# A mixture-of-experts kernel: each token's four choices numbered by expert, three of the four results loaded back as their last steps finish

### What is the reference?

```python
x = x + _L0_xattn_ref(_layernorm(x), ctx_1024, Wq, bq, Wk, bk)
...
logits = x @ gate_w.T                                # x: [1024, 256], 16 experts
scores = softmax(logits, axis=-1)
_, indices = lax.top_k(scores, 4)
weights = take_along_axis(scores, indices, axis=1)
dense_w = zeros((T, 16)).at[arange(T)[:, None], indices].add(weights)
def body(acc, params):                               # once for each expert, inner width 176
    w1e, b1e, w2e, b2e, w3e, b3e, gw = params
    h = silu(x @ w1e.T + b1e) * (x @ w3e.T + b3e)
    return acc + gw[:, None] * (h @ w2e.T + b2e), None
y, _ = lax.scan(body, zeros_like(x), (w1, b1, w2, b2, w3, b3, dense_w.T))
z = silu(x @ sw1.T + sb1) * (x @ sw3.T + sb3) @ sw2.T + sb2
return y + z                                         # added to x
```

### What was edited?

The four choices of a token, which were numbered by their score, are numbered by expert: choice 0 is the one with the lowest expert number. For that `rank` counts the chosen experts of each token with a scan and builds the table `hit` anew, and the weights come from the softmax over all 16 experts. `count_ranks`, one matmul in step 22, `last_steps` and `due_steps` find for each of the first three choices the last step in which any token has it, and turn it into a count for each scatter semaphore. SyncE waits for these counts and loads choice 0, then 1, then 2, with one load of 1 MB each, into buffers that the split weights of the first experts and the raw weights held. Only choice 3 is loaded when all steps are through, in eight loads of 128 KB. Choices 0, 1 and 3 are weighted and added by VectorE, choice 2 by TensorE. VectorE adds choices 0 and 1 for all tiles before the first tile of the sum.

```diff
@@ -50,6 +50,7 @@
 GATHERS, EARLY, LATER = 8, 12, 8
+EARLY_RANKS, COUNTED = TOPK - 1, 22
 WARM = 12
...
@@ -92,7 +93,7 @@
         w2 = arena[0:IH, :].rearrange("p (e k d) -> p e k d", e=E, k=2)
-        picked = arena[:, :].rearrange("p (t k d) -> p t k d", t=TT, k=TOPK)
+        picked_last = arena[:, 0:TT * D].rearrange("p (t d) -> p t d", t=TT)
         blocks = sb("blocks", [P, BRING, D])
...
@@ -180,6 +187,10 @@
         e_raw = spare[:, 3 * T + SC * PACK:].rearrange("p (s n) -> p s n", s=WRING)
+        picked = [spare[:, 3 * T + SC * PACK:3 * T + SC * PACK + TT * D]]
+        done_experts = split[:, 0:EARLY_RANKS].rearrange("p e a n -> p (e a n)").bitcast(F32)
+        picked += [done_experts[:, n * TT * D:(n + 1) * TT * D] for n in range(EARLY_RANKS - 1)]
+        picked = [a.rearrange("p (t d) -> p t d", t=TT) for a in picked] + [picked_last]
         xg = sb("xg", [P, RING, D])
...
@@ -194,7 +205,7 @@
-        diag = x.rearrange("p t d -> p (t d)").rearrange("p (t k q) -> p t k q", t=TT, k=2)
+        diag = x.rearrange("p t d -> p (t d)")[:, 0:TT * P].rearrange("p (t q) -> p t q", t=TT)
         dense_t = spare[0:E, 0:T]
...
@@ -299,12 +313,21 @@
             each_tile(tile)
+            by_rank = results.rearrange("(t k p) d -> k p t d", t=TT, k=TOPK)
+            sp.wait_ge(t_w_lo, E)
+            sp.wait_ge(t_up, (TT + 1) * EARLY_RANKS)
+            sp.wait_ge(due_ready, 1)
+            counts = [[sp.value_load(due[0:1, n, r:r + 1], min_val=16, max_val=16 * (TILES // RING + 1)) for n in range(RING)]
+                      for r in range(EARLY_RANKS)]
+            for r in range(EARLY_RANKS):
+                for n in range(RING):
+                    sp.wait_ge(scattered[n], counts[r][n])
+                sp.dma_start(picked[r], by_rank[r]).then_inc(early_in[r], 16)
             for n in range(RING):
                 sp.wait_ge(scattered[n], turn_of(TILES - 1 - (TILES - 1 - n) % RING))
             sp.wait_ge(t_down, TILES)
             for t in range(TT):
-                sp.dma_start(picked[:, t], results[t * TOPK * P:(t + 1) * TOPK * P, :]
-                             .rearrange("(k p) d -> p k d", p=P)).then_inc(picked_in[t], 16)
+                sp.dma_start(picked_last[:, t], results[(t * TOPK + TOPK - 1) * P:(t + 1) * TOPK * P, :]).then_inc(picked_in[t], 16)
             for t in range(TT):
...
@@ -453,8 +476,7 @@
                 act.wait_ge(shift_ready, 1)
-                act.activation(lg_exp[:], lg_exp[:], ACT.Exp)
-                act.activation(weight[:], weight[:], ACT.Exp).then_inc(weight_exp_done, 1)
+                act.activation(lg_exp[:], lg_exp[:], ACT.Exp).then_inc(weight_exp_done, 1)
...
@@ -531,9 +553,7 @@
             for t in range(TT):
-                for c in range(2):
-                    ins = act.activation(diag[:, t, c, :], cb[:, IDENT:IDENT + P], ACT.Copy, scale=weight[:, t, 2 + c:3 + c])
-                ins.then_inc(diag_ready, 1)
+                act.activation(diag[:, t, :], cb[:, IDENT:IDENT + P], ACT.Copy, scale=weight[:, t, 2:3]).then_inc(diag_ready, 1)
...
@@ -619,23 +639,56 @@
-                largest = top8[:, :, 0:1]
-                dve.tensor_tensor(lg_exp[:], lg[:], largest.broadcast_to((P, TT, E)), ALU.subtract)
-                dve.tensor_tensor(weight[:], top8[:, :, 0:TOPK], largest.broadcast_to((P, TT, TOPK)),
+                dve.tensor_tensor(lg_exp[:], lg[:], top8[:, :, 0:1].broadcast_to((P, TT, E)),
                                   ALU.subtract).then_inc(shift_ready, 1)
-            def weights():
+            def weights_by_expert():
                 dve.wait_ge(weight_exp_done, 1)
                 link(dve.reduce_sum(lg_sum[:], lg_exp[:], AX.X))
                 link(dve.reciprocal(lg_sum[:], lg_sum[:]))
-                dve.tensor_tensor(weight[:], weight[:], lg_sum[:].unsqueeze(2).broadcast_to((P, TT, TOPK)),
-                                  ALU.mult).then_inc(weight_ready, 1)
-            def weights_by_expert():
-                dve.wait_ge(weight_ready, 1)
-                link(dve.tensor_tensor(hit[:], hit[:], weight[:].unsqueeze(3).broadcast_to((P, TT, TOPK, E)), ALU.mult))
-                dve.reduce_sum(lg_exp[:], hit[:].rearrange("p t k e -> p t e k"), AX.X).then_inc(dense_ready, 1)
+                link(dve.tensor_tensor(lg_exp[:], lg_exp[:], lg_sum[:].unsqueeze(2).broadcast_to((P, TT, E)), ALU.mult))
+                link(dve.tensor_tensor(lg_exp[:], lg_exp[:], chosen[:], ALU.mult))
+            def weights_by_rank():
+                link(dve.tensor_tensor(hit[:], hit[:], lg_exp[:].unsqueeze(2).broadcast_to((P, TT, TOPK, E)), ALU.mult))
+                dve.reduce_sum(weight[:], hit[:], AX.X).then_inc(weight_ready, 1)
+            def rank():
+                dve.wait_ge(chosen_ready, B)
+                ones = sums[:, 1, :]
+                flat = chosen[:].rearrange("p t e -> p (t e)")
+                link(dve.tensor_tensor_scan(nth[:].rearrange("p t e -> p (t e)"), ones, flat, -2.0 * CH - 2, ALU.mult, ALU.add))
+                link(dve.scalar_tensor_tensor(nth[:].rearrange("p t e -> p (t e)"), flat, 2.0 * CH + 1,
+                                              nth[:].rearrange("p t e -> p (t e)"), ALU.mult, ALU.add))
+                shape = (P, TT, TOPK, E)
+                link(dve.tensor_tensor(
+                    hit[:], nth[:].unsqueeze(2).broadcast_to(shape),
+                    cb[:, PAIR:ROW].bitcast(BF16).rearrange("p (t k) -> p t k", t=TT).unsqueeze(3).broadcast_to(shape),
+                    ALU.is_equal))
+            def count_ranks():
+                with nc.allow_low_precision(reason="sums of at most eight ones: exact"):
+                    dve.reduce_sum(any_hit[:], hit[:].rearrange("p t k e -> p k e t"), AX.X).then_inc(ranks_ready, 1)
+            def last_steps(par):
+                counted = bank[0:1, DOWN + par, D:D + TOPK * E].rearrange("p (k e) -> p k e", k=TOPK)
+                link(dve.scalar_tensor_tensor(last_step[:], counted, 0.0,
+                                              step_n[0:1].unsqueeze(1).broadcast_to((1, TOPK, E)), ALU.is_gt, ALU.mult))
+            def due_steps():
+                link(dve.tensor_reduce(last_of[:], last_step[:], AX.X, ALU.max))
+                link(dve.tensor_scalar(last_of[:], last_of[:], float(RING), None, ALU.max))
+                for n in range(RING):
+                    ins = dve.tensor_scalar(due_i[:, n], last_of[:], float(RING - 1 - n), None, ALU.add)
+                link(ins)
+                dve.tensor_scalar(due[:], due_i[:], RING.bit_length() - 1, 4, ALU.arith_shift_right,
+                                  ALU.logical_shift_left).then_inc(due_ready, 1)
...
@@ -789,6 +842,8 @@
                     dve.wait_ge(scattered[slot], turn_of(j) - 16)
+                if j == COUNTED:
+                    last_steps(par)
                 dve.tensor_copy(result[:, slot, :], bank[:, DOWN + par, 0:D]).then_inc(t_result, 1)
...
@@ -804,8 +859,13 @@
                     add_base(3)
-                if j == TILES // 2:
+                if j == COUNTED - 3:
+                    count_ranks()
+                if j == COUNTED + 2:
                     weights_by_expert()
+                    due_steps()
+                if j == COUNTED + 3:
+                    weights_by_rank()
                 if j > 0:
...
@@ -863,6 +923,7 @@
             step(2, 0)
+            rank()
             place()
...
@@ -885,7 +946,6 @@
             goal_table()
-            weights()
             low_x(0, 0)
...
@@ -893,24 +953,33 @@
-            def finish(t):
+            dve.wait_ge(weight_ready, 1)
+            for r in range(2):
+                dve.wait_ge(early_in[r], 16)
+                if r > 0:
+                    dve.wait_ge(first_added, TT)
+                for t in range(TT):
+                    dve.scalar_tensor_tensor(x1[:, t, :], picked[r][:, t, :], weight[:, t, r:r + 1], x1[:, t, :],
+                                             ALU.mult, ALU.add).then_inc((first_added, second_added)[r], 1)
+            def add_sums(t):
                 dve.wait_ge(weighted, t + 1)
                 dve.wait_ge(second_added, t + 1)
                 dve.tensor_tensor(x1[:, t, :], bank[:, 2 + t % SUMS, 0:D], x1[:, t, :],
-                                  ALU.add).then_inc(y_done, 1)
+                                  ALU.add).then_inc(sums_ready, 1)
+            def finish(t):
+                dve.wait_ge(picked_in[t], 16)
+                dve.wait_ge(sums_ready, t + 1)
+                dve.scalar_tensor_tensor(x1[:, t, :], picked[TOPK - 1][:, t, :], weight[:, t, TOPK - 1:TOPK], x1[:, t, :],
+                                         ALU.mult, ALU.add).then_inc(y_done, 1)
             for t in range(TT):
-                if t == TT - 1:
+                add_sums(t)
+                if t > 0:
                     finish(t - 1)
-                dve.wait_ge(picked_in[t], 16)
-                dve.scalar_tensor_tensor(x1[:, t, :], picked[:, t, 0, :], weight[:, t, 0:1], x1[:, t, :],
```

(41 more changed lines are left out.)

### Where does the old version spend its time?

The page is one execution under the profiler, slowest core; times in us unless marked ns, Lnnn a source line. Parts: engine busy times, 40 slices in busy tenths (PEclk is TensorE's granted clock), DMA queues, the critical chain, the costliest instruction groups (busy, mean ns, idle before and its releaser), DMA issues.

```text
span 212.0 us, 4145 instructions
## 1 busy us (share of the span) xinstructions
PE 197.2 (93%) x1077; PEld 165.5 (78%) x1077; DVE 140.1 (66%) x414; ACT 87.2 (41%) x232; POOL 91.0 (43%) x103
## 2 busy tenths in 40 slices
PE   6988989999996999999999999999999999995785
PEld 4466867788974888999999999779999999974652
DVE  0599999779987267888865555754555555530584
ACT  2156674601142365666644434334434334329000
POOL 0241431000057756777767777764333444351000
PEclk9999999999999599999999999999999999998599
DMA  6970021767415887989823444443222222113996
GB/s 222 375 303 0 5 99 49 185 142 172 99 31 169 252 259 221 274 253 293 300 72 105 155 132 128 124 167 117 92 101 95 78 76 72 39 41 101 358 348 211
DMA packets 21544, 33.46 MB, mean 158 GB/s; under 512 B 3248, under 2 KB 16568, under 8 KB 21435
## 3 DMA queue, kind: packets, MB, share of 16 engines
q1 hardware_dynamic: 17443, 23.86, 36.7%
q0 software_dynamic: 3792, 8.40, 12.7%
q10 hardware_dynamic: 288, 0.93, 1.1%
HBM read 20.72 MB, written 8.26 MB: 137 GB/s over the span
## 4 chain that ended last, share of the span: by engine, by line
PE 73%; DVE 11%; DMA 9%; issue 2%; SPq 2%; POOL 1%; POOLq 0%
PE bank L1149 22%; PE bank L1170 18%; PE bank L971 5%; PE bank L1134 5%; PE bank L1159 5%; DMA arena<-results 4%; PE bank L995 4%; PE bank L1141 4%; DMA ca<-const_a 2%; PE bank L926 2%; PE bank L1212 2%; DVE arena L578 1%; PE bank L1013 1%; DMA blocks<-rows,fetch_i 1%; DVE stats L550 1%
## 5 line engine op out<-in xcount | busy, mean ns | idle before, releaser
L364 POOL DMA_INDIRECT results<-spare,goal_i x47 | 48.0, 1022 | 41.4 <-DVE spare L792 34.6
L1170 PE MATMUL bank<-arena,spare 88*128 x188 | 48.3, 380 | 0.0
L1149 PE MATMUL bank<-split,xg_hi 128*128 x188 | 46.4, 329 | 1.6 <-issue 1.6
L357 POOL DMA_INDIRECT blocks<-rows,fetch_i x32 | 32.9, 1028 | 34.7 <-DVE fetch_i L699 25.2
L1149 PEld LDWEIGHTS bank<-split,xg_hi 128*128 128x128 f32 x188 | 33.4, 192 | 2.6 <-issue 2.6
L1170 PEld LDWEIGHTS bank<-arena,spare 88*128 88x128 f32 x188 | 32.0, 190 | 2.7 <-issue 0.2
L774 DVE TENSOR_TENSOR spare<-bank,spare 128x176 f32<-128x176 f32 x47 | 16.1, 342 | 25.7 <-ACT spare L509 24.6
L1149 PE MATMUL bank<-split,xg_lo 128*128 x94 | 30.6, 326 | 0.0
L509 ACT ACTIVATE spare<-bank 128x176 f32<-128x176 f32 x47 | 14.9, 317 | 38.2 <-PE bank L1149 38.1
L504 ACT CAST xg_hi<-bank 128x256 fp32r<-128x256 f32 x47 | 17.5, 372 | 31.1 <-PE bank L1134 30.5
L792 DVE COPY spare<-bank 128x256 f32<-128x256 f32 x47 | 19.8, 422 | 13.4 <-PE bank L1170 13.4
(11 more groups left out here) (156 smaller groups left out, 268.5 us busy)
## 6 DMA issues: line engine op xcount, KB each, us to landing
xg<-blocks SPq DMA_DIRECT2D x47, 128.0 KB, 2.6
spare<-w_in SPq DMA_DIRECT2D x16, 352.0 KB, 4.9
arena<-results SPq DMA_DIRECT2D x8, 512.0 KB, 7.5
arena<-w_in SPq DMA_DIRECT2D x1, 2816.0 KB
spare<-wpack SPq DMA_DIRECT2D x3, 385.0 KB, 7.6
blocks<-xr SPq DMA_DIRECT2D x4, 256.0 KB, 6.5
rows<-blocks SPq DMA_DIRECT2D x4, 256.0 KB, 2.2
out_rows<-x SPq DMA_DIRECT2D x8, 128.0 KB, 4.0
```

What stands on the lines that cost most here:

```text
L357: pool.indirect_dma_start(out=blocks[:, t % BRING, :], out_offset=None, in_=rows[:, :], in_offset=bass.IndirectOffsetOnAxis(ap=fetch_i[:, ...
L364: pool.indirect_dma_start(out=results[:, :], out_offset=bass.IndirectOffsetOnAxis(ap=goal_i[:, j:j + 1], axis=0), in_=result[:, slot, :], ...
L1149: ins = pe.matmul(dst, a[:, par, half, :], split[:, bass.ds(e, 1), w, cols].rearrange("p a n -> p (a n)"), start=False, stop=half == KD - ...
L1170: ins = pe.matmul(dst, e_ht[:, par, half, :], w2[:, bass.ds(e, 1), half, :].rearrange("p a n -> p (a n)"), start=half == 0, stop=half == 1)
```

### What were the times without the change?

| | before |
|---|---|
| median of 3 runs | 212.64 us (211.98 to 212.94) |
| the profiled execution's own time | 213.8 us |
| its span | 212.0 us |
| PE (TensorE) busy | 197.2 us, 93% of the span |
| DVE (VectorE) busy | 140.1 us, 66% |
| ACT (ScalarE) busy | 87.2 us, 41% |
| POOL (GpSimd) busy | 91.0 us, 43% |

### What was expected?

Steps were taken as bound by TensorE, the end as paced by 4 MB of loads. Saving 4.5 us there, less 1.2 for routing and 0.4 for stalls, gained 2.9 us: 209.7 us, between 207.2 and 212.6.

### Did it help?

New time over old: 1.0195, so slower.

| | before | after |
|---|---|---|
| median (10 runs each) | 212.33 us (210.35 to 214.64) | 216.03 us (214.68 to 217.6) |
| ratio | | 1.0195, 95% interval 1.0148 to 1.0242 |
| span of the profiled execution | 212.0 us | 214.8 us |
| end of the last result copy to the end of the span | 190.19 to 212.0: 21.8 us | 190.41 to 214.8: 24.4 us |

The change makes the kernel slower. Ratios leave out the slower runs of a kernel (6 of 11 of the kernel before, where the numbering alone was timed over more rounds), so they can differ from the ratio of the medians.

A forecast was written before the change was run, and what follows sets the result against it.

The forecast's parts named there:

- a lower clock: End of the kernel, after TensorE's wait: allowance of 0.6 us, putting the last sum at 205.3 us instead of 204.7.
- Moving 3 MB of loads off the end: End of the kernel: 3 of 4 MB of loads leave it, last sum at 205.3 instead of 209.86 us, saving 4.5 us.
- When choice 2 lands: Before TensorE's sums: choice 2 complete a step or three before the end, its 1 MB load landing near 195.5 us.
- VectorE's share: End of the kernel: 32 additions from 190.2 us, 13.6 us in all, done at 203.8 us.
- TensorE's share: End of the kernel: 16 passes at 0.32 us and 12 bias passes at 0.26, 8.3 us; two VectorE additions follow, 204.7 us.
- the strongest way to a slower kernel: Choice 2 lands at 198, sums at half clock, steps stall over 1 us: 213.5 us; slower had chance 0.08.
- The routing chain: VectorE ahead of the first gather: renumbering adds a scan, a small instruction and a 128x512 one, 1.2 us in all.
- Stalls in the steps: Steps 19 to 25: count and weights add more VectorE work than they take from step 23, charged 0.4 us.

### Why was the prediction wrong?

I forecast 209.7 us, a gain of 2.9 us (1.4%); the kernel took 216.03 us, 3.7 us or 2.0% more than before. The step that failed is the time of TensorE's weighted sums at the end: forecast 8.3 us and 0.6 us for a lower clock, measured 15.9 us.

**The main cause.** At the end TensorE runs at half clock, 1.2 instead of 2.4 GHz, for the whole of the weighted sums, and these are the last chain. It computes two kinds of products there: weighings, in which a diagonal matrix weights choice 2, and bias products, whose weights fill only 32 rows. After two bias products it waits 2.4 us for the load of choice 2, the granted clock falls to 0.50 at about 194.3 us, before the load lands at 195.4, and then it stays there for 16 us, although one product follows the other. Eight weighings and six bias products at 1.15 us each, less a little for the last two weighings, end at 211.3. With nothing changed but TensorE's order (six bias products ahead of the wait, as in the kernel before) the kernel took 208.78 us instead of 216.03. With the changed order kept and five more products, whose result is not used, in the wait it took 209.65 us, and the same products took 0.63 us each. Against the kernel before in the same rounds these are ratios of 0.9874 and 0.9933 instead of 1.0195, so 6.8 and 5.6 us; behind the last result copy the profiles show 16.5 and 18.9 us instead of 24.4. So some 5.5 us or more of the time are this clock, more than the change lost. The mean granted clock of the changed kernel was 0.932 to 0.943 in all twelve executions, that of the two others 0.960 to 0.984 in fourteen.

**Moving 3 MB of loads off the end.** Right in kind, and worth at least the 4.5 us that were forecast, once the clock is out of the way. With TensorE's order put back, the stretch from the last result copy to the end took 16.5 us, where it was 21.8 before: 5.3 us less. The ratios give more: the kernel with only the numbering by expert took 1.0175 times the kernel before, the complete change with TensorE's order put back 0.9874 times, so 3.0% or 6.4 us, with wide intervals on both. As made, with 1.0195, the early loading gained nothing.

**When choice 2 lands.** Forecast near 195.5 us, measured 195.4. The number was right partly by luck. Choice 2 was complete with the fifth scatter from the end, begun at 184.06 us, and not one to three steps before the last. But the loads of choices 0 and 1, 1 MB each, had been issued by then, and this scatter landed 5.62 us after GpSimd began it, where the last scatter of the kernel before took 3.43.

**VectorE's share.** Sixteen additions for choices 0 and 1 took 6.6 us (190.34 to 196.94), forecast 7.2; that chain was never the limit.

**TensorE's share: the step that failed.** The sum had 28 passes (two to a product) in 8.3 us, at 0.32 and 0.26 us, which were the means of the kernel before. Measured were 15.9 us, 0.57 a pass. Those means belonged to another order: there all but two bias products ran ahead of the wait, mostly at full clock, and behind it twelve weighings stood in a row, broken only by short waits for loads, and had the clock back at about 201 us, 4 us after they began. The change alternates single weighings with single bias products of 32 rows; with products of 128 rows in the same places, in one run, the kernel took 209.56 us, and the clock was back after 5 us. Whether the few rows or the gaps between unlike products hold the clock down is open. I had allowed 0.6 us for a lower clock. Half clock through the sums stood in my forecast only as one of three parts of the strongest way to a slower kernel, a sum of 213.5 us; of the three only this one came, and it was enough. Slower had a chance of 8 in 100.

The Trainium skill, "TensorE: Matmul & The Clock Gate", section "What's actually happening", describes the lower rate as the resting state, which activity lifts. The two levels are what the rows show, and the weighings that stood in a row did lift it, within 4 to 5 us. An unbroken row of instructions, though, was not enough: 16 us of them here did not. The same page, section "HAM oscillation — how this bites in real kernels", tells of short stretches of products that start slow again after each wait for a DMA; this case's wait of 2.4 us did the same, with the difference that the cost did not end with the start.

**The routing chain.** I had put 1.2 us for the three new instructions; they took 1.5 (45.87 to 47.37 us). But the first gather's table came 2.0 us later. TensorE, which waits for tables of the same chain at 53 us, stood idle for 0.8 us, fell to half clock from 57.7 to 61.1 us, and VectorE waited for it. The same wait and fall were in all seven profiles of a kernel with the numbering and not in the profile of the kernel before. Alone on the kernel before, the numbering cost 2.3 us by the medians, 1.75% by the ratio (1.0 to 2.5%), where the forecast had 1.6 us with the stalls. That it costs something is shown, where it does is not. In the changed kernel the last result copy came only 0.2 us later than before. In two profiles with the numbering alone (one of them without the search for the last steps) it came 0.7 and 0.9 us later, and the stretch behind it was 1.3 and 2.1 us longer, as TensorE got its clock back there only after 206 us instead of at 201.

**Stalls in the steps.** Forecast 0.4 us; nothing found. Without the search for the last steps the numbering cost as much as with it, as far as the runs resolve it (ratios 1.0157 and 1.0175), and from the ninth result copy to the last the steps took 89.75 us before (100.02 to 189.77) and 89.10 after (100.89 to 189.99).

### What carries over to other kernels?

When a change leaves TensorE a wait close to the end, price what follows at the clock the rows show behind such waits, and look at what brings the clock back: here work that could run ahead of the wait belonged there, and the 32-row products did not belong between single full ones behind it. A mean duration taken from rows before holds only for the order it was measured in. And before adding instructions to a chain that another engine waits for, look whether that engine's clock hangs on not waiting.

### What did the runs show of the hardware that I had not expected?

- TensorE stayed at half clock through 16 us of back-to-back f32 products when 128-row and 32-row weights alternated singly, but the same alternation held full clock once it was there (0.63 us a product, with five more products put ahead of it). The state depended on what came before, not on this work alone.
- A 256-column f32 product cost 0.43 us at full clock when it alternated with others of 128 rows, and 0.63 when it alternated with those of 32 rows; at half clock 0.85 and 1.15. Six 32-row products in a row took 2.85 us in the kernel before, under 0.48 each, nearly all at full clock. So the price seems to lie in the change between the two kinds, not in the 32 rows.
- The clock fell while TensorE was at work: during the bias products with 32 rows at 193.6 us in the kernel with six of them ahead, and at 191.6 us within the five added products of the other. Both times a wait of 1.1 us lay some 2 us back. The kernel before had the same wait and the same six bias products, and kept 1.00 up to the last of them, at 194.4 us.
- The changed kernel and the one with five products added are the same up to the end of the steps, and yet the profiled executions came there 2.2 us apart (last result copy at 189.99 and 187.83 us). From 70 to 76 us the granted clock was 0.84, 0.50 and 0.81 in the one, in three stretches of 2 us, and 1.00 in the other.
